# Weighted values by 64-row halves, one reader for the ring, and x added in TensorE's banks

### Which function is being tuned?

```python
x = x + xattn(layernorm(x), ctx)      # 16 heads of 32, q and k and v with biases, Wo
x = x + attn(layernorm(x))            # 32 heads of 32 over 64 rows, norm of the output with gamma, beta
x = x + ffn(layernorm(x))             # 512 -> 2048 -> 512, weights rounded to 8 bits, LoRA of rank 16

# inside xattn
attn = softmax(clip(q @ k.T * scale, -1e4, 1e4))
attn = where(any(isnan(attn)), 1 / 512, attn)      # over all batches: a NaN anywhere counts
out  = (attn @ v) @ Wo + bo
```

### What does the change do?

- The weighted values of a step are eight fp32 products instead of four: each takes one head's 64 columns of turned probabilities and its 33 value columns, and writes its own 64 partitions of the bank. The outputs of a group of four steps are then taken in one operation.
- VectorE reads all of rest, in seven pairs; ScalarE none. ScalarE copies the turned probabilities of every step.
- The units of the second batch row come in another order, keys mixed with values, and step 5 has none.
- The uniform product uses the high and low parts of mean and Wv in fp32r, six products in step 11, instead of three fp32 products in steps 10 to 12.
- `keep_warm`: 24 products at the start instead of 9, none in steps 13 to 15, two after the steps.
- Loads: x ahead of Wk's last part, wq ahead of wv, wo between the pieces of wqkv, wout after half of the scores, wpj after the last scores.
- x is added by a product with the identity into the banks of the output projection. VectorE takes norm 1's statistics and the normalised x from the banks, and copies x out of them afterwards; the third piece of the second attention waits for that copy.
- The statistics of the first half of norm 2 stand ahead of the scales of the last weights.

```diff
         block = st.enter_context(nc.Block())
-        UNITS = [(kind, b, u) for b in range(B) for kind in ("keys", "values") for u in range(DC)]
-
-        BESIDE = {0: [6], 1: [7], **{n: [n + 6] for n in range(2, 10)}}
-
-
-        SEEN_BESIDE_BY_ACT = {1: (2,), 2: (3,), 3: (4,), 4: (5,), 6: (8,), 7: (9,), 8: (12,), 9: (13,)}
-        SEEN_BESIDE_BY_DVE = {0: 0, 6: 6, 8: 10}
+        UNITS = [(kind, 0, u) for kind in ("keys", "values") for u in range(DC)]
+        UNITS += [("values", 1, 0), ("keys", 1, 0), ("values", 1, 1), ("values", 1, 2), ("keys", 1, 1), ("values", 1, 3), ("keys", 1, 2), ("keys", 1, 3)]
+
+        BESIDE = {0: 6, 1: 7, 2: 8, 3: 9, 4: 10, 6: 11, 7: 12, 8: 13, 9: 14, 10: 15}
+
+
+        SEEN_AFTER_MAXIMUM = {0: 0}
+        SEEN_AFTER_CLAMP = {2: 4}
+        SEEN_LAST = {1: 2, 4: 6, 6: 8, 7: 10, 8: 12}
         WK_PARTS = slice(0, P), slice(P, 2 * P), slice(2 * P, D)
...
         def seen(i):
-            pairs_before = sum(i >= v for v in BY_VECTOR)
-            if any(i in (v, v + 1) for v in BY_VECTOR):
-                return seen_by_dve, pairs_before
-            return seen_by_act, i + 1 - 2 * pairs_before
-
-        def turned_copied(n):
-
-            return (copied_by_dve, n + 1) if n < BY_SCALAR else (copied_by_act, n + 1 - BY_SCALAR)
+            return rest_seen, i // 2 + 1
+
+        def buffer(i):
+
+            return rest[(i + 2) % RING]
         def output_half(i):
...
-            for i in (1, 2):
-                sp.dma_start(wk_raw[:, :, WK_PARTS[i]], a["wk"][:, :, WK_PARTS[i]]).then_inc(wk_loaded[i], DMA)
+            sp.dma_start(wk_raw[:, :, WK_PARTS[1]], a["wk"][:, :, WK_PARTS[1]]).then_inc(wk_loaded[1], DMA)
             sp.dma_start(resid[:], a["x"]).then_inc(x_loaded, DMA)
+            sp.dma_start(wk_raw[:, :, WK_PARTS[2]], a["wk"][:, :, WK_PARTS[2]]).then_inc(wk_loaded[2], DMA)
             sp.dma_start(col_biases[:], a["col_biases"]).then_inc(cols_loaded, DMA)
+            sp.dma_start(wq[:], a["wq"]).then_inc(wq_loaded, DMA)
             sp.dma_start(wv_raw[:], a["wv"]).then_inc(wv_loaded, DMA)
-            sp.dma_start(wq[:], a["wq"]).then_inc(wq_loaded, DMA)
...
             for i in range(RESTS):
                 if i >= RING:
                     sp.wait_ge(*seen(i - RING))
-                sp.dma_start(rest[(i + 2) % RING][:], a["rest"][:, i * REST:(i + 1) * REST]).then_inc(rest_loaded[(i + 2) % RING], DMA)
-                if i == 8:
-                    sp.dma_start(wo[:], a["wo"]).then_inc(wo_loaded, DMA)
+                sp.dma_start(buffer(i)[:], a["rest"][:, i * REST:(i + 1) * REST]).then_inc(rest_loaded[(i + 2) % RING], DMA)
             for piece, last in zip(PIECES, (9, 9, 11, 12, 13, 13)):
                 sp.wait_ge(*seen(last))
-                if last > 10:
-                    sp.wait_ge(*seen(11))
                 sp.dma_start(wqkv[:, piece], a["wqkv"][:, piece]).then_inc(wqkv_loaded[piece], DMA)
-
-            sp.wait_ge(q_ready, 1)
+                if piece == PIECES[1]:
+                    sp.dma_start(wo[:], a["wo"]).then_inc(wo_loaded, DMA)
...
             sp.wait_ge(unit_ready, len(UNITS))
             for i in range(4):
                 sp.dma_start(wfc_raw[:, i, :], a["wfc"][:, i, :]).then_inc(wfc_loaded[i], DMA)
-
+            sp.wait_ge(scores_ready, PAIRS)
+            sp.dma_start(wout[:], a["wout"]).then_inc(wout_loaded, DMA)
             sp.wait_ge(scores_ready, B * PAIRS)
-            sp.dma_start(wout[:], a["wout"]).then_inc(wout_loaded, DMA)
+            sp.wait_ge(uniform_turned, 1)
+            for i in range(4):
+                sp.dma_start(wpj_raw[:, 4 * i:4 * i + 4, 0:D], a["wpj"][:, 4 * i:4 * i + 4, :]).then_inc(wpj_loaded[i], DMA)
             sp.wait_ge(piece_ready, 2)
             sp.dma_start(bfc_raw[:], a["b_fc"]).then_inc(bfc_loaded, DMA)
-            for i in range(4):
-                sp.dma_start(wpj_raw[:, 4 * i:4 * i + 4, 0:D], a["wpj"][:, 4 * i:4 * i + 4, :]).then_inc(wpj_loaded[i], DMA)
             sp.wait_ge(piece_ready, 6)
...
-            act.wait_ge(ctx1_loaded, DMA)
-            for c in range(CC):
-                act.activation(cth[1][:, c, :], ctx_raw[1][:, c, :], ACT.Copy, accum_out=ctxsum[:, c, 1:2]).then_inc(ctx_high, 1)
+            for r in (2, 3):
+                act.copy(high_queries(r, r ^ 2), queries(r)).then_inc(q_is_high, 1)
...
             def copy_turned(n):
                 act.wait_ge(turned, n + 1)
-                act.wait_ge(pv_ready, n - 1)
-                act.copy(probsT[n % 2][:], T_ps[n % 2][:]).then_inc(copied_by_act, 1)
-
+                if n >= 2:
+                    act.wait_ge(pv_ready, n - 1)
+                act.copy(probsT[n % 2][:], T_ps[n % 2][:]).then_inc(probs_copied, 1)
+
+            def high_context(c):
+                act.activation(cth[1][:, c, :], ctx_raw[1][:, c, :], ACT.Copy, accum_out=ctxsum[:, c, 1:2]).then_inc(ctx_high, 1)
+
+            act.wait_ge(ctx1_loaded, DMA)
+            high_context(0)
+            high_context(1)
             unit(5)
             for n in range(B * PAIRS):
                 exponentials(n)
-                if n > BY_SCALAR:
+                if n in BESIDE:
+                    unit(BESIDE[n])
+                if n >= 1:
                     copy_turned(n - 1)
-                for w in BESIDE.get(n, ()):
-                    unit(w)
-                for i in SEEN_BESIDE_BY_ACT.get(n, ()):
-                    see_rest(i)
+                if n == 0:
+                    high_context(2)
             copy_turned(B * PAIRS - 1)
...
-                first, second = rest[(i + 2) % RING], rest[(i + 3) % RING]
-                k = seen(i)[1]
+                first, second = buffer(i), buffer(i + 1)
                 for n in (i, i + 1):
                     dve.wait_ge(rest_loaded[(n + 2) % RING], (n // RING + 1) * DMA)
-                at_k = NANS - len(BY_VECTOR) + k - 1
-                dve.scalar_tensor_tensor(first[:], first[:], 0.0, second[:], ALU.mult, ALU.mult, accum_out=nansum[:, at_k:at_k + 1]).then_inc(seen_by_dve, 1)
+                at_k = B * PAIRS + i // 2
...
-            def copy_turned(n):
-                dve.wait_ge(turned, n + 1)
-                if n >= 2:
-                    dve.wait_ge(pv_ready, n - 1)
-                dve.tensor_copy(probsT[n % 2][:], T_ps[n % 2][:]).then_inc(copied_by_dve, 1)
-
             def take_outputs(g):
                 b, half = g // 2, g % 2
                 dve.wait_ge(pv_ready, 4 * g + 4)
-                o = O_ps[g % 2][:, 0:8 * VW].rearrange("p (j e d) -> p j e d", j=4, e=2)
-                dve.reciprocal(rsum[:], o[:, :, 0, DH]).then_inc(sum_inverted, 1)
+                o = O_ps[g % 2][:, 0:4 * VW].rearrange("p (j d) -> p j d", j=4)
+                dve.reciprocal(rsum[:], o[:, :, DH]).then_inc(sum_inverted, 1)
                 dve.wait_ge(sum_inverted, g + 1)
-                for e in range(2):
-                    rows = slice(64 * e, 64 * e + 64)
-                    dst = outs[rows, b, half * P:(half + 1) * P].rearrange("p (h e) -> p h e", h=4)
-                    dve.tensor_tensor(dst, o[rows, :, e, 0:DH], rsum[rows].unsqueeze(2).to_broadcast((64, 4, DH)), ALU.mult).then_inc(out_taken, 1)
+                dst = outs[:, b, half * P:(half + 1) * P].rearrange("p (h e) -> p h e", h=4)
+                dve.tensor_tensor(dst, o[:, :, 0:DH], rsum[:].unsqueeze(2).to_broadcast((P, 4, DH)), ALU.mult).then_inc(out_taken, 1)
...
             for n in range(N):
                 if n + 1 < N:
                     maximum(n + 1)
-                if 0 < n <= BY_SCALAR:
-                    copy_turned(n - 1)
+                if n in SEEN_AFTER_MAXIMUM:
+                    see_rest(SEEN_AFTER_MAXIMUM[n])
                 clamp(n)
-                for w in BESIDE.get(n, ()):
-                    unit(w)
+                if n in SEEN_AFTER_CLAMP:
+                    see_rest(SEEN_AFTER_CLAMP[n])
+                if n in BESIDE:
+                    unit(BESIDE[n])
+                if n in SEEN_LAST:
+                    see_rest(SEEN_LAST[n])
                 if n == 0:
-                    dve.wait_ge(ctx_high, 2 * CC)
-                    low(ctl[1][:], ctx_raw[1][:], cth[1][:], ctx_low)
+                    for c in range(CC):
+                        dve.wait_ge(ctx_high, CC + c + 1)
+                        low(ctl[1][:, c, :], ctx_raw[1][:, c, :], cth[1][:, c, :], ctx_low)
+                if n == 4:
                     dve.tensor_scalar(ctxmean[:], ctxsum[:], 1.0 / S, None, ALU.mult).then_inc(mean_ready, 1)
-                if n in SEEN_BESIDE_BY_DVE:
-                    see_rest(SEEN_BESIDE_BY_DVE[n])
+                    dve.wait_ge(mean_ready, 1)
+                    dve.tensor_copy(mean_parts[:, :, 0, :], ctxmean[:]).then_inc(mean_ready, 1)
+                    dve.wait_ge(mean_ready, 2)
+                    low(mean_parts[:, :, 1, :], ctxmean[:], mean_parts[:, :, 0, :], mean_ready)
+                    dve.wait_ge(ident_ready, 2)
```

(108 more changed lines are left out.)

30 lines of the change are left out of this document (13 added, 17 removed).

### Where does the old version spend its time?

How to read it: one execution, slowest core, us unless ns; L and a number is a source line. 1 busy time by engine, 2 the same in 40 slices (tenths; PEclk the granted TensorE clock), 3 DMA queues, 4 the chain that set the end, 5 groups by cost and what they waited for, 6 DMA issues and landing times.

```text
span 163.1 us, 2770 instructions; the slowest of 8 cores (159.0 to 163.1 us)
## 1 busy us (share of the span) xinstructions
PE 151.8 (93%) x1064; PEld 124.5 (76%) x1064; DVE 116.0 (71%) x216; ACT 97.6 (60%) x173; POOL 21.9 (13%) x27
## 2 busy tenths in 40 slices
PE   7696899799999999699999999999999999899993
PEld 7454697588888888565997769998647889778992
DVE  0447869899888997574564489835939949999543
ACT  3456759759999881886360041114589899893500
POOL 8201000000000000000000053000824531700000
PEclk9999999999999999999998799999999999999999
DMA  4899999955999979999999999889971000000001
GB/s 111 154 297 346 330 344 328 334 208 167 273 272 323 343 281 294 297 303 344 350 321 338 352 340 346 273 225 354 345 289 57 0 0 0 0 4 0 0 0 64
DMA packets 8884, 36.72 MB, mean 225 GB/s; under 512 B 868, under 2 KB 2404, under 8 KB 7112
## 3 DMA queue, kind: packets, MB, share of 16 engines
q1 hardware_dynamic: 8872, 36.55, 69.3%
HBM read 36.29 MB, written 0.26 MB: 224 GB/s over the span
## 4 chain that ended last, share of the span: by engine, by line
issue 50%; PE 36%; DMA 5%; DVE 4%; SPq 2%; POOL 1%; ACT 0%; POOLq 0%
PE banks L1063 9%; PE banks L1192 5%; DMA resid<-x_dram 5%; PE banks L1169 5%; PE banks L1071 4%; PE banks L1134 4%; DVE stats L583 1%; PE banks L1116 1%; PE banks L1091 1%; PE banks L930 1%; PE banks L1182 1%; PE banks L1104 1%; PE banks L924 1%; POOL rstd L363 1%; SPq L302 1%
## 5 line engine op out<-in xcount | busy, mean ns | idle before, releaser
L363 POOL TENSOR_TENSOR rstd<-variance,power 128x1 f32<-128x1 f32 x4 | 3.3, 821 | 95.9 <-DVE variance L590 95.9
L976 PE MATMUL banks<-vals,probsT 128*128 128x66 f32 x128 | 16.2, 267 | 0.0
L406 ACT ACTIVATE rest<-rest 128x1792 f32<-128x1792 f32 x8 | 13.6, 1703 | 3.2 <-DMA rest<-rest_dram 3.0
L976 PEld LDWEIGHTS banks<-vals,probsT 128*128 128x128 f32 x128 | 15.6, 192 | 0.0
L1063 PE MATMUL banks<-xnT,wqkv 128*128 128x128 f32 x128 | 14.7, 276 | 0.0
L930 PE MATMUL banks<-ones 128*128 128x128 f32 x88 | 13.6, 309 | 1.0 <-DVE ones L624 1.0
L1063 PEld LDWEIGHTS banks<-xnT,wqkv 128*128 128x128 f32 x128 | 14.4, 192 | 0.1
L930 PEld LDWEIGHTS banks<-ones 128*128 128x128 f32 x88 | 12.6, 220 | 2.3 <-issue 1.1
L655 DVE TENSOR_REDUCE rawmax<-banks 128x1 f32<-128x512 f32 x16 | 11.0, 690 | 3.4 <-PE banks L958 3.2
L612 DVE SCALAR_TENSOR_TENSOR keys<-banks,col_biases,keys 64x512 fp32r<-64x512 f32 x16 | 12.0, 750 | 1.9 <-ACT keys L414 1.4
L915 PE MATMUL banks<-cth,wkh 128*128 128x512 f32 x24 | 10.6, 444 | 2.4 <-DVE ctl L604 1.6
(11 more groups left out here) (175 smaller groups left out, 343.8 us busy)
## 6 DMA issues: line engine op xcount, KB each, us to landing
rest<-rest_dram SPq DMA_DIRECT2D x14, 896.0 KB, 13.0
wqkv<-wqkv_dram SPq DMA_DIRECT2D x6, 1024.0 KB, 14.2
wfc_raw<-wfc_dram SPq DMA_DIRECT2D x4, 1024.0 KB, 23.1
wpj_raw<-wpj_dram SPq DMA_DIRECT2D x4, 1024.0 KB, 13.3
wout<-wout_dram SPq DMA_DIRECT2D x1, 2048.0 KB, 26.2
wq<-wq_dram SPq DMA_DIRECT2D x1, 1024.0 KB, 12.3
wo<-wo_dram SPq DMA_DIRECT2D x1, 1024.0 KB, 14.4
ctx_raw<-ctx_dram SPq DMA_DIRECT2D x3, 256.0 KB, 4.8
```

Of the source, the lines that this page charges most:

```text
L406: act.activation(rest[(i + 2) % RING][:], rest[(i + 2) % RING][:], ACT.Copy, scale=0.0, accum_out=nansum[:, B * PAIRS + k - 1:B * PAIRS + ...
L976: mm = pe.matmul(O_ps[g % 2][:, (j % 4) * 2 * VW:(j % 4 + 1) * 2 * VW], probsT[n % 2][:, c * P:(c + 1) * P], pair, start=(c == 0), stop=(c ...
```

### What were the times without the change?

| | |
|---|---|
| time, median of 3 runs | 167.27 us (165.28 to 174.17) |
| profiled execution, its own time | 164.88 us |
| span of its slowest core (core 0) | 163.1 us; the others 159.0 to 162.7 |
| mean granted TensorE clock of the cores | 0.979 to 1.000 |
| busy in the span | TensorE 151.8, weight load 124.5, VectorE 116.0, ScalarE 97.6, GpSimd 21.9 us |
| moved by DMA | 36.72 MB, mean 225 GB/s, mostly 270 to 350 GB/s up to 122 us |
| first attention's steps, weighted values of the last included | 26.56 to 87.0 us |
| first product of the second attention | 96.97 us |
| ScalarE reads one rest buffer | 8 times, mean 1703 ns, and 186 ns for the accumulator |
| VectorE reads two rest buffers | 3 times, mean 2018 ns |
| VectorE copies the turned probabilities | 10 times, mean 691 ns; ScalarE 6 times, 587 ns |
| VectorE adds x to the attention's output | 2 times, mean 425 ns |

### Did it help?

Change in run time: -3.0%.

The changed kernel took 159.91 us (median of 4 runs, 159.66 to 160.7) and the kernel before 166.28 us (median of 4, 164.58 to 174.17). The ratio is 0.9704 with a 95% interval of 0.9636 to 0.9771; it leaves out the runs of 167.27 and 174.17 us, which fell in a slower state of the chip, so that it compares 164.93 with 160.04 us on average, a gain of 4.9 us. The profiled executions took 164.88 us before (span 163.1) and 159.94 us after (span 158.1).

A forecast was written before the change was run, and what follows sets the result against it. The prediction took TensorE to set the pace in the first attention. It stated a gross gain of 9.3 us, less about 1.5 us for latency, leaving near 8 us: 159.2 us, range 155 to 163.5.

The forecast's parts named there:

- the late ring buffer: First attention: with VectorE reading the ring instead of ScalarE, the buffer behind a 1.26 us pause would block no exponential.
- TensorE sets the pace of the steps: First attention: a head pair with a projection unit takes 3.85 us, and TensorE never pauses in it.
- 0.27 us a pair and 4.3 us in all for the weighted values: First attention: sixteen narrow records at 0.034 us take 0.54 instead of 0.81 us, saving 0.27 us per pair, 4.3 in all.
- 1.5 us that latency was to take back: First attention: five pairs without a unit become held by maximum-to-exponential latency, not TensorE, taking back about 1.5 us.
- the uniform product, 1.7 us: First attention: the uniform product in split form falls from 3.1 us to about 1.4 us.
- x in the banks: Norm 1 read from the banks: about 0.5 us saved on the path, against about 0.7 us for four fp32 records.
- Norm 2's early statistics: Norm 2: forming the early half of its statistics sooner gives 0.3 us.
- The earlier wq and x: Loads at the beginning: the earlier wq was to end a 0.66 us pause at 18.53.
- The 0.9 us for the filling products: First attention loop: filling products go from six to none, with two after it, some 0.9 us.
- the 1.26 us pause: First attention: the pause at 68.40 behind the late ring buffer, expected to block no exponential after the change.
- the gross 9.3: Whole kernel: the total gain stated before latency takes back about 1.5 us, leaving near 8 us.
- The strongest rival: VectorE, with seven ring reads and all key corrections, starves TensorE, its clock falls: 171 us; slower was given 0.03.

The follow-up runs named there:

- the run on the other chip: The changed kernel run again unaltered on another chip: 158.32 us, ratio 0.9661 to the kernel before.

### Why was the prediction right in direction and range, and 3 us too hopeful?

**The main cause of the measured outcome.** The kernel became 4.9 us faster because the sixteen steps of its first attention got shorter, 53.78 to 48.10 us from the first to the sixteenth scores on the slowest cores of the two traces; 0.9 us of that came back behind them (16.70 to 17.62 us from there to the second attention). Undoing one part at a time shows what did it, on cores that no late load and no clock drop disturbs. There the stretch from the first scores to the second attention went from 67.14 to 63.15 us. Put back alone, the weighted values cost 2.4 us, the old division of reading, copying and units 1.3 us, the uniform product 1.0 us, and x added by VectorE gave 0.7 us. The slowest cores gained another 0.8 us of the 4.9, because the late ring buffer cost them 1.8 us before (17.28 instead of 15.48 us from the eleventh to the sixteenth scores) and 1.0 us after (15.34 instead of 14.36). In run time the new division is worth most: with it undone alone the kernel took 162.16 us against 158.32 us on the same chip (3.3 us by their ratios to the kernel before), since ScalarE then waits for late ring buffers ahead of its exponentials, and TensorE stood still for up to 2.04 us and then ran at a lower clock.

The four parts sum to the 4.0 us of the undisturbed core, but that close agreement is partly luck. The filling products lie in the same stretch, 1.38 us of TensorE by the rows of before (0.45, 0.44 and 0.49 us) and 0.55 us after, and they were not undone alone; so the effects must overlap somewhere, and where is not shown.

**Right: TensorE sets the pace of the steps.** The prediction took a step with a unit to be TensorE's alone. After the change such a step has no pause either and takes 3.75 us instead of 3.85 to 3.88.

**The step that failed most: 0.27 us a pair and 4.3 us in all for the weighted values.** The prediction took 0.034 us a record from products of the second attention with 64 weight columns, though with 64 moving columns and not 33. The pace was nearly so, 0.037 us, but the change from 128-column to 64-column weights costs 0.09 us in front of every step's products (turning 0.53 instead of 0.44 us) and about 0.03 us behind them, which leaves 0.10 to 0.12 us a step with a unit. With the weighted values put back alone the stretch grew by 2.4 us, 0.15 us a step on average, since the last steps gave more. The estimate had taken a pace from inside a long run of equal products and left out the boundary, and there are sixteen of them.

**Failed: 1.5 us that latency was to take back.** The prediction held that the steps without a unit would come to wait for the maximum and the exponential. On an undisturbed core of the changed kernel TensorE was busy for 60.04 of the 60.15 us between the second scores and the second attention. This term was nearly nothing, and without it the forecast would have lain 1.5 us further off.

**Mis-sized: the uniform product, 1.7 us.** By its starts the product gave 1.45 us, 2.85 to 1.40 (the 3.1 us of the prediction are busy time). The prediction left out that its two parts are summed in the turning, which went from 0.33 to 0.98 us. Put back alone it cost 1.0 us.

**Mis-sized: x in the banks.** The prediction gave it 0.5 us for the addition dropped and charged 0.7 us on the path, a net 0.2 us loss; the loss was 0.68 us, by which the stretch was shorter with x added by VectorE instead. The two products took 0.53 us each, 1.06 together, the addition gave 0.42 us nearly as supposed, but the normalised x, 540 ns a half from the banks against 410 from SBUF, was not in the sum. The Trainium skill, VectorE: DVE Perf Modes, "Why PSUM operands drop a tier", says that VectorE has one read port for PSUM and that an fp32 operand there takes the slowest mode; the rows agree for this operation, while the statistics took 432 ns from the banks and 416 to 427 from SBUF.

**Half right: the late ring buffer.** The prediction said that it would block no exponential once ScalarE no longer reads it. Directly it doesn't, but VectorE now waits for it, 1.20 us in the trace of after, and makes the maxima and the clamps that the exponentials and the turning wait for. Between the eleventh and the sixteenth scores the cores of that run took 15.25 us or more, those that got the buffer in time in the run on the other chip 14.36 us. So one microsecond of the gain was still withheld by the loads.

**Not in the prediction: the second scores.** TensorE waited 1.10 us for the queries' copies ahead of the second scores before, and 0.20 us after, since ScalarE makes two of the four. The 0.9 us are part of the 1.3 us of the new division: with the old division the wait stays at 0.16 us, and two later steps become longer by 0.53 and 0.46 us.

**Small: the rest.** Norm 2's early statistics were forecast at 0.3 us and gave 0.24 (5.50 to 5.26 us from the last turned maxima to the turning of the norm). The earlier wq and x brought the first scores forward by 0.95 us on the median core, but not on the slowest, which waited 1.36 us for a part of its context. The 0.9 us for the filling products were not isolated; TensorE's rows have 0.83 us less of them.

**The sum itself.** The terms that the prediction lists give 9.6 us with the 1.26 us pause, and 8.9 after the charge for x, and not the gross 9.3 from which it takes 1.5 to reach 8.

**The strongest rival did not happen.** VectorE with seven ring reads did not starve TensorE into a lower clock in the steps. Each of the two profiled executions has two cores with a drop behind the steps, each costing 1.56 us, in the same place.

The forecast of 159.2 us came nearer to 159.91 than its parts deserve, and that is luck: it took 8 us off a median of 167.27 us, while the two runs of the kernel before that the comparison rests on took 164.58 and 165.28 us, and the gain was 4.9 us. A starting point 2.3 us too high made up for most of a gain 3.2 us too large.

### What carries over to other kernels?

A pace that is read inside a long run of equal products holds for such a run; where products of another width are put between wide ones in every step, the change-over has to be priced too, and here it took 0.12 of the 0.27 us that a step was to save. Work moved from VectorE into accumulating banks is worth its TensorE time only where TensorE has that time to spare: beside a saturated TensorE, dropping one addition of 0.42 us from the path cost two products of 0.53 us and a slower read, 0.7 us in all. And a reader that may wait for a late load should stand behind the work of its engine that others need, whichever engine it is.

### What did the runs show of the hardware?

Where two 64-column halves of the array take turns, the same work is done sooner: sixteen fp32 records of 64 weight columns and 33 moving columns needed 0.59 us taking turns and 0.85 us one half after the other, with the same data and the same instructions (their weight loads alone 0.55 and 0.80 us). The Trainium skill, TensorE: Matmul & The Clock Gate, "Part 3: Packing small matmuls — row/col tiling", has weight loads overlap with running products only where the row groups differ. Here the rows were the same 128 and only the columns differed, and the order still made 0.26 us; the measurement decides, and which part of a record it is that overlaps no row here tells.

The same loads land at different times from core to core and from chip to chip: the read of the last pair of ring buffers began at 60.7 to 62.2 us on the first chip after a wait of 1.1 us or more on every core, while on the other chip three of the eight cores did not wait, and core 0 began at 59.7 us after 0.4 us of waiting. And a core can lose more than such a wait. With the division of work put back, TensorE of core 7 paused 2.04 us before 69.72 us and then ran slowly, 0.77 us for a scores product that takes 0.47 otherwise. Windows of that core (window, us, busy of each engine, granted clock, DMA share, GB/s):

```profile
66.00:70.00 4.00, 1.96 (x23) 1.54 (x24) 2.17 (x5) 3.34 (x8) 0.00 (x0) 0.88 0.99 305
70.00:74.00 4.00, 4.00 (x26) 2.41 (x26) 1.72 (x6) 1.88 (x6) 0.00 (x0) 0.50 0.99 344
74.00:78.00 4.00, 4.00 (x31) 2.73 (x30) 1.35 (x4) 1.36 (x4) 0.00 (x0) 0.76 1.01 330
```

TensorE was busy for 1.96 of the 4 us to 70 us; in the next window it was busy all along at a granted clock of 0.50, which is the 1.2 GHz level, and was back at 2.4 GHz only inside the third. From the eleventh to the sixteenth scores this core took 17.80 us and a core without the pauses 12.65, while the two pauses are 2.94 us together. The Trainium skill, TensorE: Matmul & The Clock Gate, "Part 1: The HAM clock gate (the "warmup" mystery)", describes the gate as one that activity releases; the trace agrees in that the clock fell behind a stretch of low activity and rose again behind a busy one. The drop that the slowest cores have behind the steps is of another kind. Windows of 1 us of after, core 3 and then core 0:

```profile
82.00:83.00 1.00, 1.00 (x18) 0.67 (x16) 0.96 (x4) 0.00 (x0) 0.00 (x0) 1.00 0.96 307
83.00:84.00 1.00, 1.00 (x4) 0.85 (x4) 0.04 (x1) 0.00 (x0) 0.00 (x0) 0.71 1.03 329
84.00:85.00 1.00, 1.00 (x3) 0.74 (x3) 0.00 (x0) 0.00 (x0) 0.00 (x0) 0.50 1.07 363
```

```profile
81.00:82.00 1.00, 1.00 (x4) 0.64 (x5) 0.51 (x3) 0.00 (x0) 0.00 (x0) 1.00 0.93 259
```

TensorE of core 3 stands as busy in every microsecond from 74 us on, and still its clock fell to 0.50 soon after 83 us and stayed low into the window from 86 to 87 us; core 0 went through the same products at 1.00. What sets this drop off on some cores and not on others no run here shows.
